# One block for the preparation of weights, the first norm and the memory queries, with two contexts loaded in it

### What is the reference?

```python
x = x + _L0_xattn_ref(_layernorm(x, axis=-1), W_qkv, W_o, beta_q, beta_k, gate, log_tau, ctx_2048, ctx_2048, 54)
# in it, for each batch:
Q = (x @ W_qkv.T)[..., :D]
alpha, tau = sigmoid(gate), exp(log_tau)
coef = (alpha * beta_q + (1 - alpha) * beta_k) * D ** -0.5 * tau
scores = coef * einsum('bsd,bnd->bsn', Q, K_mem)          # K_mem = V_mem = ctx_2048
scores = where(scores < top_k(scores, 54)[0][..., -1:], -inf, scores)
out = softmax(scores) @ V_mem @ W_o.T
# then an expert layer, a quantized head attention on the same context, and a last feed-forward layer
```

### What was edited?

The three blocks after `prepare_weights` go away, and their work is written out in `prepare_weights`, without loops. X is loaded in four quarters with a semaphore each, the first quarter ahead of the small inputs; statistics, deviation and inverse are taken for each quarter, and scaling, transposes, copies and query products for each group of four batches. The transposes write into the banks that held the turned weights. Contexts 0 and 1 are loaded behind X in the same block, into tiles that are now made outside it; `memory_attention` loads the two first masks, then contexts 2 and 3.

```diff
+QUARTER = B // 4
...
+    xn = [g.sb(f"xn{u}_a", [S, GROUP, D]) for u in range(2)]
+    xt = [[turned[names[u * KC + k]][:].rearrange("p k d -> p (k d)") for k in range(KC)] for u in range(2)]
+    qp = [g.ps(f"q0p{k}", [P, BANK]) for k in range(KC)]
...
+            def load_quarter(q):
+                n = QUARTER
+                sp.dma_start(t["X"][:, q * n:(q + 1) * n, :],
+                             w["x"][q * n:(q + 1) * n].rearrange("b s d -> s b d")).then_inc(x_in[q], 16)
+
+            load_quarter(0)
             for i, n in enumerate(("beta_q", "beta_k", "gate", "log_tau")):
                 sp.dma_start(sc[:, i:i + 1], w[f"L0_xattn_{n}"].partition_broadcast(P)).then_inc(s_in, 16)
+            sp.dma_start(raw_gate[:], w["L0_ffn_gate_w"]).then_inc(s_in, 16)
+            sp.dma_start(raw_b1[:], w["L0_ffn_b1"].rearrange("e (f p) -> (e f) p", p=P)).then_inc(s_in, 16)
+            for q in range(1, 4):
+                load_quarter(q)
             for n in ("bq", "bv", "bo"):
                 sp.dma_start(t[f"{n}_row"][:], w[f"L1_xattn_{n}"].partition_broadcast(S)).then_inc(rows_in, 16)
             for k in range(KC):
                 sp.dma_start(t["bk"][:, k:k + 1], w["L1_xattn_bk"][k * P:(k + 1) * P].rearrange("(h d) -> d h", d=DH),
                              allow_slow_non_contiguous=True).then_inc(rows_in, 16)
-            for q in range(4):
-                n = B // 4
-                sp.dma_start(t["X"][:, q * n:(q + 1) * n, :],
-                             w["x"][q * n:(q + 1) * n].rearrange("b s d -> s b d")).then_inc(rows_in, 16)
-            sp.dma_start(raw_gate[:], w["L0_ffn_gate_w"]).then_inc(gate_in, 16)
-            sp.dma_start(raw_b1[:], w["L0_ffn_b1"].rearrange("e (f p) -> (e f) p", p=P)).then_inc(gate_in, 16)
-            sp.wait_ge(rows_in, 16 * 9)
+            for b in range(2):
+                load_context(sp, t["C"][b], w["ctx_2048"], b, t["c_in"][b])
+            sp.wait_ge(rows_in, 16 * 5)
...
-            dve.wait_ge(rows_in, 16 * 9)
+            nm = Chain(dve, stat_chain)
+
+            def statistics(q):
+                a, z = q * QUARTER, (q + 1) * QUARTER
+                dve.wait_ge(x_in[q], 16)
+                for b in range(a, z):
+                    dve.bn_stats(st[:, b, :], t["X"][:, b, :]).then_inc(stat, 1)
+                dve.wait_ge(stat, z)
+                nm.put(dve.tensor_tensor(ms[:, a:z], st[:, a:z, 1], st[:, a:z, 4], ALU.add))
+                nm.put(dve.tensor_tensor(df[:, a:z], st[:, a:z, 1], st[:, a:z, 4], ALU.subtract))
+                nm.link(dve.tensor_tensor(var[:, a:z], st[:, a:z, 2], st[:, a:z, 5], ALU.add))
+                nm.put(dve.tensor_scalar(t["mean"][:, a:z], ms[:, a:z], 0.5, None, ALU.mult))
+                nm.link(dve.scalar_tensor_tensor(out=df[:, a:z], in0=df[:, a:z], scalar=0.25, in1=df[:, a:z], op0=ALU.mult, op1=ALU.mult))
+                dve.scalar_tensor_tensor(out=var[:, a:z], in0=var[:, a:z], scalar=1.0 / D, in1=df[:, a:z], op0=ALU.mult,
+                                         op1=ALU.add).then_inc(var_done, 1)
+
+            def inverse(q):
+                a, z = q * QUARTER, (q + 1) * QUARTER
+                dve.wait_ge(std_done, q + 1)
+                nm.link(dve.reciprocal(t["rstd"][:, a:z], sd[:, a:z]))
+
+            def scale(gi):
+                if gi >= 2:
+                    dve.wait_ge(xt_full, (gi - 1) * KC)
+                for j in range(GROUP):
+                    b = gi * GROUP + j
+                    dve.tensor_scalar(xn[gi % 2][:, j, :], t["X"][:, b, :], t["mean"][:, b:b + 1], t["rstd"][:, b:b + 1],
+                                      ALU.subtract, ALU.mult).then_inc(xn_ready, 1)
+
+            statistics(0)
+            for q in range(4):
+                inverse(q)
+                scale(2 * q)
+                if q < 3:
+                    statistics(q + 1)
+                scale(2 * q + 1)
+            dve.wait_ge(rows_in, 16 * 5)
             ch.link(dve.tensor_scalar(t["bq_row"][:], t["bq_row"][:], float(DH) ** -0.5, None, ALU.mult))
...
-            act.wait_ge(s_in, 64)
+            act.wait_ge(s_in, 96)
...
+            def deviation(q):
+                a, z = q * QUARTER, (q + 1) * QUARTER
+                act.wait_ge(var_done, q + 1)
+                act.activation(sd[:, a:z], var[:, a:z], ACT.Sqrt, bias=t["ln_eps"][:]).then_inc(std_done, 1)
+
+            def copy_rows(gi):
+                for k in range(KC):
+                    act.wait_ge(xt_full, gi * KC + k + 1)
+                    act.activation(t["XNT"][:, k, gi * GT:(gi + 1) * GT], xt[gi % 2][k][:, 0:GT], ACT.Copy).then_inc(xt_copied, 1)
+
+            def copy_queries(gi):
+                for o in range(KC):
+                    act.wait_ge(q_full, gi * KC + o + 1)
+                    act.activation(t["QT"][:, o, gi * GT:(gi + 1) * GT], qp[o][:, 0:GT], ACT.Copy,
+                                   scale=t["coef"][:, 0:1]).then_inc(q_free, 1)
+
+            deviation(0)
+            for gi in range(GROUPS):
+                copy_rows(gi)
+                if gi % 2 == 0 and gi < GROUPS - 2:
+                    deviation(gi // 2 + 1)
+                if gi:
+                    copy_queries(gi - 1)
+            copy_queries(GROUPS - 1)
...
-            pe.wait_ge(gate_in, 32)
-            pe.wait_ge(copied, len(names))
+            pe.wait_ge(s_in, 96)
...
-def norm_stats(g, t, tag):
...
-def norm_turn(g, t, tag, out, f8=False):
...
-def memory_queries(g, t):
...
+            def turn_rows(gi):
+                pe.wait_ge(xn_ready, (gi + 1) * GROUP)
+                if gi == 0:
+                    pe.wait_ge(own_rows, 2)
+                if gi == 1:
+                    pe.wait_ge(copied, len(names))
+                if gi >= 2:
+                    pe.wait_ge(xt_copied, (gi - 1) * KC)
+                for k in range(KC):
                     for j in range(GROUP):
+                        last = pe.transpose(xt[gi % 2][k][:, j * S:(j + 1) * S], xn[gi % 2][:, j, k * P:(k + 1) * P], t["ident"][0:S, 0:S])
+                    last.then_inc(xt_full, 1)
+            def queries(gi):
+                pe.wait_ge(xt_copied, (gi + 1) * KC)
+                for o in range(KC):
+                    if gi:
+                        pe.wait_ge(q_free, (gi - 1) * KC + o + 1)
+                    elif o == 0:
+                        pe.wait_ge(own_rows, 4)
                     for k in range(KC):
+                        last = pe.matmul(qp[o][:, 0:GT], t["q0T"][:, k, o * P:(o + 1) * P], t["XNT"][:, k, gi * GT:(gi + 1) * GT],
                                          start=(k == 0), stop=(k == KC - 1))
                     last.then_inc(q_full, 1)
 
+            for gi in range(GROUPS):
+                turn_rows(gi)
+                if gi:
+                    queries(gi - 1)
+            queries(GROUPS - 1)
...
-    C = [g.sb(f"ctx{u}", [P, CHUNKS, D]) for u in range(CS)]
+    C = t["C"]
...
-            for u in range(CS):
+            for u in range(2):
+                load_mask(u, u)
+            for u in range(2, CS):
                 load(u, u)
-                if u < 2:
-                    load_mask(u, u)
             store_turned(0)
...
+                t["C"] = [g.sb(f"ctx{u}", [P, CHUNKS, D]) for u in range(4)]
+                t["c_in"] = [g.sem(f"c_in{u}") for u in range(4)]
                 scope(prepare_weights, w)
-                scope(norm_stats, "a")
-                scope(norm_turn, "a", t["XNT"])
-                scope(memory_queries)
                 scope(memory_attention, w, ct_dram)
```

More of the change, by code:

```diff
@@ L135, in prepare_weights @@
     raw_gate, raw_b1 = g.sb("raw_gate", [E, D]), g.sb("raw_b1", [E * FC, P])
-    gate_in, gate_turned = g.sem("gate_in"), g.sem("gate_turned")
+    gate_turned = g.sem("gate_turned")
+    st = g.sb("stats_a", [S, B, 6])
+    ms, df, var, sd = (g.sb(f"{n}_a", [S, B]) for n in ("msum", "mdiff", "var", "std"))
+    xn = [g.sb(f"xn{u}_a", [S, GROUP, D]) for u in range(2)]
+    xt = [[turned[names[u * KC + k]][:].rearrange("p k d -> p (k d)") for k in range(KC)] for u in range(2)]
+    qp = [g.ps(f"q0p{k}", [P, BANK]) for k in range(KC)]
+    x_in = [g.sem(f"x_in{q}") for q in range(4)]
+    stat, stat_chain, var_done, std_done = g.sem("stat_a"), g.sem("stat_chain_a"), g.sem("var_done_a"), g.sem("std_done_a")
+    xn_ready, xt_full, xt_copied = g.sem("xn_ready_a"), g.sem("xt_full_a"), g.sem("xt_copied_a")
+    q_full, q_free = g.sem("q0_full"), g.sem("q0_free")
     copied, rows_in, dve_chain, act_done = g.sem("wt_copied"), g.sem("rows_in"), g.sem("prep_chain"), g.sem("prep_act")
@@ L223, in _ @@
             act.wait_ge(gate_turned, 1)
-            act.activation(t["gT"][:], turned["wk"][:, 0, 0:KC * E].rearrange("p (k e) -> p k e", k=KC), ACT.Copy).then_inc(own_rows, 1)
-            act.activation(t["b1_all"][:], turned["wk"][:, 0, E * FC:2 * E * FC], ACT.Copy).then_inc(own_rows, 1)
```

(35 more changed lines are left out.)

### What did one profiled run look like?

The page is one execution under the profiler, slowest core; times in us unless marked ns, Lnnn a source line. Parts: engine busy times, 40 slices in busy tenths (PEclk is TensorE's granted clock), DMA queues, the critical chain, the costliest instruction groups (busy, mean ns, idle before and its releaser), DMA issues. The chain is left out here.

```text
span 3220.1 us, 78844 instructions
## 1 busy us (share of the span) xinstructions
PE 2917.4 (91%) x29424; PEld 1971.1 (61%) x29424; DVE 1978.0 (61%) x5707; ACT 1648.3 (51%) x2573; POOL 714.0 (22%) x818
## 2 busy tenths in 40 slices
PE   3699969988999995899999999999999999999967
PEld 2466646666666663466666666666666666666645
DVE  3477888882444445565656566665656666565758
ACT  2455535542243443455556565555556555555567
POOL 0010101110000002322323232232323233232227
PEclk6899989987999997999999999999999999999989
DMA  2555535532011012545354444535354453535321
GB/s 65 179 193 197 198 132 205 190 114 94 22 46 30 25 32 80 142 108 133 87 134 103 118 125 113 130 92 134 98 124 118 114 129 96 139 89 130 79 66 42
DMA packets 117024, 358.03 MB, mean 111 GB/s; under 512 B 12019, under 2 KB 43695, under 8 KB 108335
## 3 DMA queue, kind: packets, MB, share of 16 engines
q1 hardware_dynamic: 116782, 354.37, 39.2%
HBM read 143.82 MB, written 68.55 MB: 66 GB/s over the span
## 5 line engine op out<-in xcount | busy, mean ns | idle before, releaser
L1699 DVE TENSOR_REDUCE block_max<-front 100x1 f32<-100x512 f32 (+1 forms) x1536 | 961.2, 653 | 686.2 <-PE front L1469 682.2
L1627 ACT ACTIVATE probs<-hs 128x800 f32<-128x800 f32 (+1 forms) x768 | 619.9, 837 | 100.4 <-PE hs L1505 98.5
L1469 PE MATMUL front<-k_stack,hq_stack 96*100 96x512 bf16 (+1 forms) x1536 | 511.2, 377 | 20.4 <-DVE block_max L1699 13.9
L1676 POOL TENSOR_TENSOR k_rest<-k_rest,k_parts 128x512 f32<-128x512 f32 (+1 forms) x192 | 211.3, 1101 | 1174.2 <-ACT k_parts L1608 1173.3
L1505 PEld LDWEIGHTS hs<-hq_stack,k_stack 99*128 99x128 bf16 x6144 | 355.9, 98 | 104.8 <-ACT probs L1627 12.4
L1505 PE MATMUL hs<-hq_stack,k_stack 99*128 99x100 bf16 x6144 | 404.2, 207 | 3.3 <-ACT probs L1627 2.1
L1457 PE MATMUL front<-wvT,hctxT 128*128 128x256 f32 x1536 | 383.7, 393 | 3.8 <-ACT k_rest L1606 2.2
L1452 PE MATMUL front<-hctxT,wkT 128*128 128x512 f32 (+1 forms) x768 | 358.9, 591 | 20.2 <-DMA hctxT<-context_turned 16.1
L1612 ACT ACTIVATE values<-front 128x512 f32<-128x512 f32 x192 | 114.6, 597 | 462.8 <-PE front L1457 462.8
L1521 PE MATMUL hacc<-probs,values 128*17 128x100 f32 x12288 | 345.8, 251 | 6.1 <-ACT probs L1627 5.6
L1521 PEld LDWEIGHTS hacc<-probs,values 128*17 128x17 f32 x12288 | 247.1, 97 | 164.6 <-issue 136.3
(11 more groups left out here) (274 smaller groups left out, 3356.6 us busy)
## 6 DMA issues: line engine op xcount, KB each, us to landing
k_stack<-k_parts SPq DMA_DIRECT2D x384, 361.0 KB, 7.0
context_turned<-ctxT SPq DMA_DIRECT2D x32, 1444.0 KB, 6.9
hctxT<-context_turned SPq DMA_DIRECT2D x32, 1444.0 KB, 11.2
ctx<-in_ctx_dram SPq DMA_DIRECT2D x32, 1408.0 KB
mask<-in_mask_BxSxS_ff_dram SPq DMA_DIRECT2D x32, 564.1 KB
q_stacks<-q_stackT SPq DMA_DIRECT2D x32, 300.0 KB, 2.6
hq_stack<-q_stacks SPq DMA_DIRECT2D x64, 150.0 KB, 2.2
W<-in_L_ffn_w_dram SPq DMA_DIRECT2D x4, 1024.0 KB, 6.0
```

Of the source, the lines that this page charges most:

```text
L1469: last = pe.matmul(r[0:S, 0:m], QS[u][0:STACK, h, :], KS[u][0:STACK, h, c:c + m], start=True, stop=not masked)
L1627: act.activation(pr[v % PRS][0:WIDTH[j], :, :], sc[v % 2][0:WIDTH[j], :, 0:HQ * S], ACT.Exp).then_inc(e_done, 1)
L1676: pool.tensor_tensor(rest, rest, kparts[:, 0, k, c:c + z], ALU.subtract).then_inc(mid_done, 1)
L1699: dve.tensor_reduce(bmax[:, h, n:n + 1], r[0:S, 0:BLOCKS[n][1]], AX.X, ALU.max).then_inc(free[i % RING], 1)
```

### How fast was the old version?

| | us |
|---|---|
| median of three runs | 3216.75 |
| profiled execution, its own time | 3221.87 |
| its span in the trace | 3220.1 |
| PE busy in the span | 2917.4 (91%) |
| DVE busy | 1978.0 (61%) |
| ACT busy | 1648.3 (51%) |
| last query product ends | about 91.3 |
| first context transpose | 98.91 |
| first scores copied, DVE begins to search them | 111.24 |

### Faster or slower?

Change in run time: +1.5%.

The changed kernel takes 3266.13 us (median of four runs, 3261.32 to 3267.86) against 3217.03 us before, now the median of four runs too: ratio 1.0151, interval 1.0138 to 1.0165. It is 49 us slower, where 38 us less were forecast. The profiled execution has a span of 3263.2 us.

What follows compares the result with a forecast made beforehand. TensorE was taken to limit the new first block and bound the memory loop; 27 us from earlier products, 6 from the context and 5 from the first store summed to 38 us, so 3179 us, range 3168 to 3196.

Steps and rivals of the forecast that it cites:

- VectorE starts on the first quarter of X at about 17 us: First block: VectorE can begin at about 17 us; before, X landed at 33 us with VectorE idle for 21.7 us.
- The query products end at 64 us in place of 91, 27 us saved: First block: TensorE becomes the limit, products start at about 31 us, first two groups at half clock; 27 us saved.
- The context is there, 6 us saved: Entry to the memory attention: TensorE's 7.6 us wait for the first context shrinks, saving 6 us.
- The first store is queued behind less, 5 us more for the copy of the second context: Memory attention entry: first store queued behind 4.1 MB in place of 7, second context's copy some 5 us further forward.
- Sum 38 us, 3179 us: Whole kernel: 27 + 6 + 5 = 38 us saved, giving 3179 us; chance 0.93 of faster by over 0.2%.
- TensorE bounds the memory loop, and nothing later can give the gain back but the clock: Memory loop: all savings lie on TensorE's path into it, so the 38 us last unless the clock takes them.
- The fear of a low clock, with 3199 us or in the worst case 3217: Half clock throughout ends first block at 84 us, 3199 us; another 18 us lost in memory loop's first batches, 3217 us.

Runs made afterwards that it cites:

- 602: Loop body at instruction 602: changed kernel, 3266 us; also kernel before with 32 increments added, 3300 us, and changed kernel with early loads taken back, 3271 us.
- 730: Changed kernel with 128 idle semaphore increments added on VectorE, 64 at the end of the first block and 64 ahead of the first choose: 3259.27 us.
- 570: The kernel before, without the change or added instructions; VectorE's loop body begins at instruction 570: 3217 us.
- 698: Changed kernel with 96 idle semaphore increments added on VectorE, 48 at the end of the first block and 48 ahead of the first choose: 3180.94 us.
- 826: Changed kernel with 224 idle semaphore increments added on VectorE, 112 at the end of the first block and 112 ahead of the first choose: 3180.6 us.

### Why was the prediction wrong?

The main cause is instruction fetch on VectorE. The change writes VectorE's statistics and scalings out in place of loops and so moves the long loop body of the memory attention by 32 instructions. In the new place each of its 13 jumps back stops VectorE for some 5 us while instructions are fetched (62.3 us of idle time with no cause in the program, 65 more instruction packets). VectorE's other waits grow by 23 us, of which 3.3 are there in a good place too; that the rest comes of the stops putting the engines out of step is argued. Two runs show this from both sides: with 96 VectorE instructions added that do no work, and nothing else, the changed kernel takes 3180.94 us in place of 3266.13; with 32 of them added to the kernel before, inside a wait, that one takes 3300.15 us in place of 3217.26. So the placement costs 85.2 us in the one and 82.9 in the other; the change itself, in a good place, saves 36 us of 3217. The order of the loads is not the cause: the changed kernel with the early loads of the contexts taken back kept the stops (61.3 us) and took 3271.15 us.

Point by point:

- *VectorE starts on the first quarter of X at about 17 us.* Right: 16.00 us.
- *The query products end at 64 us in place of 91, 27 us saved.* Right in direction, too small: they end at 55.6 us, 35.7 us saved. All parts of the estimate were too dear. The second group of four batches was turned at 28 us and not at 31. The half clock was expected for two groups of products; it was there for one (eight products in 4.20 us, later ones in 2.88). A group cost 2.7 us of products and 0.7 of transposes at the full clock (33.02 to 35.73 and 32.33 to 33.02 us), where 3 and 1.2 were put: the 24.4 us that the 3 came from were not nearly all at full clock, as the granted clock stood at 0.50 up to 72 us, in their first 5 us.
- *The context is there, 6 us saved.* TensorE's wait of 7.6 us ahead of the first context became 1.1 us: 6.5 us.
- *The first store is queued behind less, 5 us more for the copy of the second context.* That copy came 45.5 us earlier, of which the first context transpose accounts for 42.2; 3.3 us remain.
- *Sum 38 us, 3179 us.* With the loop in a good place (96 or 224 instructions added) it is 3181 us, but that this lies so near is in part luck. The gain at the entry was larger than the 38 us, 45.5 us up to the copy of the second context, and not all of a gain there lasts: with 224 added VectorE's searches begin 41.9 us earlier than in the kernel before and end 38.5 us earlier, and the time is 36.7 us shorter (3180.6 against 3217.26).
- *TensorE bounds the memory loop, and nothing later can give the gain back but the clock.* This is the step that failed. Something else gave the gain back, and more: the stops at VectorE's jumps back, which the sum had at nothing. VectorE has next to no slack there, although TensorE is the busier one: in the kernel before it begins the search of a batch in the moment that it ends the batch before, at 228.68 us after the first jump back. So 62.3 us of stops lengthen the memory attention by 85.7. The loop's code was taken as free, because the diff does not touch it. Its instructions are the same; their position is not.
- *The fear of a low clock, with 3199 us or in the worst case 3217.* Neither happened: the clock rose earlier than assumed, and the masks ahead of contexts 2 and 3 cost nothing that shows, as the old order of the loads was 5 us slower. In the slow loop the clock was granted at 0.88 to 0.91 in stretches where it had been 0.98 to 1.00, but as a consequence of the placement: with 224 instructions added it was 1.00 again from 500 to 600 us, where the changed kernel has 0.91.

The Trainium skill, page Runtime: NRT & Kernel Launch, section Instruction fetch mechanics, names the mechanism: "A taken branch whose target isn't in the current 2-page window forces a DMA fetch of the target page before execution can continue". The stops at the jumps back agree, at about 5 us each. The same section of the Trainium skill gives blocks of 16 KiB, 256 instructions, of which two are held. An estimate by that: a body of 301 instructions fits in two blocks unless it begins in the last 44 of the 256 places of a block, so two slow positions cannot lie 128 apart, wherever the blocks begin. Measured, 602 and 730 were both slow (3266 and 3259 us), and 570, 698 and 826 all fast. The packets on q14 have 8192 bytes, half of the 16 KiB, while those of the other instruction queue, q8, have 3.38 MB in 206, which is 16 KiB each. For VectorE's loop the measurement decides: a shift by 128 or 256 instructions changes nothing, one by 32 does.

What stays open: a period of 64 instructions would fit the five positions as well as one of 128, which only the size of the packets speaks for; where between the two tested places, 58 and 90 modulo 128, the stops begin; and how many blocks are held. Counted from the start of the program, the body touches three blocks of 128 in the fast places and four in the slow ones; that four of them, with one fetched ahead, are one too many would fit every kernel measured, and the five packets for each return too, but no run shows it.

### What carries over to other kernels?

A change to code ahead of a long loop moves the loop, and a loop of a few hundred instructions (301 here) on an engine with little slack can lose several us at each jump back by that alone. When a kernel gets slower in a stage that the change doesn't touch, look for waits on "issue" at the loop's first instruction, one less of them than the loop has iterations, and for more instruction packets on the page. Then add instructions that do no work ahead of the loop, where the engine waits anyway, before the change itself is judged, and try more than one number: here 96 and 224 took the stops away and 128 did not. A comparison of two versions is safe only with such loops placed alike; how short a body has to be for its place not to matter, no run here shows.

### What did the runs show of the hardware?

- 32 instructions of no use, placed in an idle stretch of VectorE, cost the kernel before 82.9 us; 96 in the changed kernel saved 85.2 us.
- For this body of 301 instructions a shift by 32 instructions brought the stops or took them away, and shifts by 128 and 256 changed nothing. Each return in a bad place went with five 8192-byte packets and stopped VectorE for 4.6 to 4.8 us on average (59.7 to 62.3 us in 13 stops). In a good place the loop ran nearly without such packets: none between 240 and 700 us in the kernel before, one with 96 or with 224 instructions added.
- 224 added increments on VectorE moved the first search by only 1.6 us (69.3 against 67.7 us), as they ran where it waited for others.
- TensorE's granted clock was 0.50 from 17.3 us on and 1.00 from 31 us on, in the first products, which had begun at 28.30 us. In the kernel before it stayed at 0.50 through the transposes from 50.6 to 66.9 us and the first 5 us of the products behind them.
